# A mixture-of-experts stage with its first layer turned, its first weights streamed and its second layer split into fp32r products

### What is the reference?

```python
x = x + _L1_ffn_ref(_layernorm(x), router_w, w1, w2, expert_scale)

def _L1_ffn_ref(hidden_states, router_w, w1, w2, expert_scale):
    xf = hidden_states.reshape(-1, 256)                       # 4096 rows
    probs = softmax(xf @ router_w.T)                          # 8 experts
    top_w, top_idx = top_k(probs, 2)
    top_w = softmax(top_w)
    combine = sum(one_hot(top_idx, 8) * top_w[..., None], axis=1)
    h = silu(einsum('td,efd->tef', xf, w1))                   # 1024 hidden
    y = einsum('tef,edf->ted', h, w2) * expert_scale[None, :, None]
    return einsum('te,ted->td', combine, y)
```

### What does the change do?

- First layer: the weights are now stationary and the turned rows move (128 columns), so the hidden layer comes out turned, and the transposes of the hidden rows are gone. `w1` is no longer held in SBUF: SyncE loads the tile's expert, 1 MB, into one of two buffers as soon as the first layer of two tiles earlier is through.
- Second layer: hidden values and `w2` are each split into a high and a low fp32r part, and three fp32r products replace one float32 product. `w2` is split once, in the router's block (16 pieces, copied by ScalarE, subtracted by VectorE). For the hidden values ScalarE applies SiLU twice, to a rounded and an exact copy, and VectorE subtracts. There are two banks for the result.
- Scatters are issued one tile later in GpSimd's program. The number of tiles is 71 and no longer rounded up to 72.
- Router: comparisons have bfloat16 operands in another order of dimensions; the product with the block number moves from GpSimd to VectorE; the tile's expert is worked out ahead of that loop; the normalized rows go to the table before the shares; the statistics of the last normalization are in the router's block and no longer in one of their own.

```diff
-TILES += TILES % 2
+PAIRS = TILES // 2
+PIECES = 2 * FC
+HALF = HID // 2
...
+        def load_w1(sp, i, k):
+
+            e = sp.value_load(tile_off[0:1, bass.ds(2 * i + k, 1)], min_val=0, max_val=EXPERTS - 1)
+            sp.dma_start(w1[:, k, :, :], w["w1"][:, :, bass.ds(e * HID, HID)]).then_inc(w1_loaded[k], 16)
...
             @block.scalar
             def _(act):
+                def high_weights(which):
+                    for f in which:
+                        nc.scalar.copy(w2_piece(w2_high, f), w2_piece(w2_low, f)).then_inc(high_ready, 1)
+
+                w2_loads.wait(act)
+                high_weights(range(2))
+                statistics_scalar(nc, core, act, 6, slice(0, WINDOWS))
+                high_weights(range(2, 8))
...
+                    if c == 1:
+                        high_weights(range(8 + g, 9 + g))
...
+                for f in range(PIECES):
+                    dve.wait_ge(high_ready, f + 1)
+                    v.tensor_tensor(w2_piece(w2_low, f).bitcast(F32R), w2_piece(w2_low, f), w2_piece(w2_high, f), ALU.subtract).then_inc(low_ready, 1)
...
-                    size = [P, BATCH, TILES]
-                    v.tensor_tensor(same[:, j % 2 * BATCH:j % 2 * BATCH + BATCH, :], w["tile_no"][:, 0:TILES].unsqueeze(1).broadcast_to(size),
-                                    place_of(1, j).unsqueeze(2).broadcast_to(size), ALU.is_equal).then_inc(same_ready, 1)
...
+                    size = [P, TILES, BATCH]
+                    v.tensor_tensor(same[:, j % 2, :, :], w["tile_no16"][:, 0:TILES, :], place_of(1, j).broadcast_to(size), ALU.is_equal).then_inc(same_ready, 1)
+                    v.tensor_tensor(is_place[:, j % 4, :, :], w["tile_no16"][:], place_of(0, j).broadcast_to([P, P, BATCH]), ALU.is_equal).then_inc(is_place_ready, 1)
+                    dve.wait_ge(same_ready, j + 1)
+                    v.tensor_tensor(is_tile[:, j, 1, :, :], same[:, j % 2, :, :], w["block_no16"][:, j * BATCH:(j + 1) * BATCH].unsqueeze(1).broadcast_to(size),
+                                    ALU.mult).then_inc(far_ready, 1)
...
+            @block.sync
+            def _(sp):
+                with sp.Fori(1, PAIRS) as i:
+                    for k in range(2):
+                        sp.wait_ge(h_full, 4 * i + 2 * k - 2)
+                        load_w1(sp, i, k)
+                sp.wait_ge(h_full, 4 * PAIRS - 2)
+                load_w1(sp, PAIRS, 0)
...
                     for half in range(2):
...
-                        for c in range(DC):
-                            mm = nc.tensor.matmul(h_ps[half][:], rowsT[:, k % 2, c, :], w1[:, c, bass.ds(e * HID + half * 512, 512)], start=(c == 0), stop=(c == DC - 1))
+                        wait(pe, h_ready, 2 * t + half - 1)
+                        for f in range(4):
+                            for c in range(DC):
+                                at = half * HALF + f * P
+                                mm = nc.tensor.matmul(h_ps[half][:, f * P:(f + 1) * P], w1[:, k % 2, c, at:at + P], rowsT[:, k % 2, c, :],
+                                                      start=(c == 0), stop=(c == DC - 1))
                         mm.then_inc(h_full, 1)
...
                     for f in range(FC):
                         if f % 4 == 0:
-                            pe.wait_ge(hT_ready, 2 * t + f // 4 + 1)
-                        mm = nc.tensor.matmul(y_ps[:], hidT[:, f, :], w2[:, f, bass.ds(e * D, D)], start=(f == 0), stop=(f == FC - 1))
+                            pe.wait_ge(hid_ready, 2 * t + f // 4 + 1)
+                        at = bass.ds(e * D, D)
+                        for n, (h, v) in enumerate(((hid_high, w2_high[:, f, at]), (hid_low, w2_high[:, f, at]), (hid_high, w2_low[:, f, at].bitcast(F32R)))):
+                            mm = nc.tensor.matmul(y_ps[k % 2][:], h[:, k % 2, f, :], v, start=(f == 0 and n == 0), stop=(f == FC - 1 and n == 2))
                     mm.then_inc(y_full, 1)
 
-                def tile(i, k, first=False):
+                def tile(i, k, more):
                     hidden_layer(i, k)
-                    output_layer(i, k - 1, first)
-                    turn_rows(i, k + 1)
-                    turn_hidden(i, k)
+                    if more:
+                        turn_rows(i, k + 1)
+                    output_layer(i, k - 1)
...
+                        high = hid_high[:, k % 2, 4 * half:4 * half + 4, :].rearrange("p f t -> p (f t)")
+                        nc.scalar.activation(high, h_ps[half][:], ACT.Silu)
+                        wait(act, hid_ready, 2 * t + half - 1)
+                        nc.scalar.activation(hid[:, half, :], h_ps[half][:], ACT.Silu).then_inc(h_ready, 1)
```

More of the change, by code:

```diff
@@ L1080, with moe_blocks @@
 TILES = (WINDOWS * P * TOPK + EXPERTS * (P - 1)) // P
-TILES += TILES % 2
+PAIRS = TILES // 2
+PIECES = 2 * FC
+HALF = HID // 2
 ROW = D + EXPERTS
 BATCH = 8
-def moe_blocks(nc, core, w, loads, w1_loads, out):
+def moe_blocks(nc, core, w, loads, w2_loads, out):
     local = ExitStack()
@@ L1102, in moe_blocks, with w2_piece @@
         sums = out.rearrange("b p d -> (b p) d")
-        w1, w2 = w["w1"], sb("w2", [P, FC, EXPERTS * D])
-        w2_loads = Loads(core, "moe_w2")
-        w2_loads.add_parts(w2, w["w2"])
+        w2_low, w2_high = w["w2"], sb("w2_high", [P, FC, EXPERTS * D], F32R)
         take, put = sb("take", [P, TILES], U32), sb("put", [P, TILES], U32)
-        chosen = sb("chosen", [P, TILES, EXPERTS])
-        out_set = sem("out_set")
+        chosen_space = sb("chosen", [P, TILES + 1, EXPERTS])
+        chosen = chosen_space[:, 0:TILES, :]
+        out_set, high_ready, low_ready = sem("out_set"), sem("high_ready"), sem("low_ready")
         tile_off = sb("tile_off", [P, TILES], I32)
+        def w2_piece(t, f):
+            return t[:, f // 2, (f % 2) * EXPERTS * D // 2:(f % 2 + 1) * EXPERTS * D // 2]
+        w1 = core.x[:].rearrange("p b d -> p (b d)")[:, 0:2 * DC * HID].rearrange("p (k c h) -> p k c h", k=2, c=DC)
+        w1_loaded = [sem(f"w1_loaded{i}") for i in range(2)]
+        def load_w1(sp, i, k):
+            e = sp.value_load(tile_off[0:1, bass.ds(2 * i + k, 1)], min_val=0, max_val=EXPERTS - 1)
+            sp.dma_start(w1[:, k, :, :], w["w1"][:, :, bass.ds(e * HID, HID)]).then_inc(w1_loaded[k], 16)
         router = ExitStack()
@@ L1117, in rpsum @@
                 return router.enter_context(nc.psum_tensor(f"route_{n}", shape, F32))
[L1119 to L1120 removed]
+            xn = rsb("xn", [P, WINDOWS, D])
+            space = rsb("space", [P, 6 * WINDOWS * EXPERTS])
             shape = [P, WINDOWS, EXPERTS]
@@ L1126, in moe_blocks @@
             listed, empty, far = (space[:, 4 * per + k * TILES:4 * per + (k + 1) * TILES] for k in range(3))
-            spans = chosen[:].rearrange("p t e -> p (t e)")
+            spans = chosen_space[:].rearrange("p t e -> p (t e)")
             hot1, hot2 = (spans[:, k * per:(k + 1) * per].rearrange("p (b e) -> p b e", e=EXPERTS) for k in range(2))
+            share = space[:, 4 * per + 3 * TILES:5 * per + 3 * TILES].rearrange("p (b e) -> p b e", e=EXPERTS)
             hot = prob
@@ L1135, in moe_blocks @@
             slot_i = spans[:, 2 * per:2 * per + TOPK * WINDOWS].bitcast(I32).rearrange("p (k b) -> p k b", k=TOPK)
+            blocks = WINDOWS * TOPK
             halves = [run[1].rearrange("p b e -> p (b e)")[:, i * 4 * WINDOWS:(i + 1) * 4 * WINDOWS] for i in range(2)]
-            place_i, place = (t.rearrange("p (a k b) -> p a k b", a=2, k=TOPK) for t in (halves[0].bitcast(I32), halves[1]))
-            of_tile = t8.rearrange("p b e -> p (b e)")[:, 0:TILES]
-            blocks = WINDOWS * TOPK
+            place_i, place = (t.rearrange("p (a k b) -> p a k b", a=2, k=TOPK) for t in (halves[0].bitcast(I32), halves[1][:, 0:blocks].bitcast(BF16)))
             batches = blocks // BATCH
-            words = core.x[:].rearrange("p b d -> p (b d)")
+            words = xn[:].rearrange("p b d -> p (b d)")
             marks = [0, 4 * BATCH * P // 2]
[L1143 to L1147, removed]
+            marks += [marks[1] + blocks * TILES, marks[1] + blocks * TILES + BATCH * TILES]
+            is_place = words[:, marks[0]:marks[1]].bitcast(BF16).rearrange("p (r t n) -> p r t n", r=4, n=BATCH)
+            is_tile = words[:, marks[1]:marks[2]].bitcast(BF16).rearrange("p (j a t n) -> p j a t n", a=2, t=TILES, n=BATCH)
+            same = words[:, marks[2]:marks[3]].bitcast(BF16).rearrange("p (r t n) -> p r t n", r=2, n=BATCH)
+            over = words[:, marks[3]:marks[3] + TILES * EXPERTS].rearrange("p (t e) -> p t e", e=EXPERTS)
+            of_tile = words[:, marks[3] + TILES * EXPERTS:marks[3] + TILES * (EXPERTS + 1)]
             turned = [rpsum(f"turned{i}", [P, TOK]) for i in range(4)]
@@ L1169, in _ @@
                 sp.dma_start(out[WINDOWS], core.x[:, 0, :]).then_inc(out_set, 16)
-                w2_loads.start(sp)
+                at = table.rearrange("(b p) d -> p b d", p=P)
+                sp.wait_ge(xn_ready, WINDOWS)
```

(132 more changed lines are left out.)

101 lines of the change are left out of this document (26 added, 75 removed).

### What does the profiler show before the change?

How to read it: one execution, slowest core, us unless ns; L and a number is a source line. 1 busy time by engine, 2 the same in 40 slices (tenths; PEclk the granted TensorE clock), 3 DMA queues, 4 the chain that set the end, 5 groups by cost and what they waited for, 6 DMA issues and landing times. The chain is left out here.

```text
span 3058.7 us, 49410 instructions
## 1 busy us (share of the span) xinstructions
PE 2710.2 (89%) x15652; PEld 1825.4 (60%) x15653; DVE 1539.4 (50%) x3307; ACT 1178.3 (39%) x4438; POOL 882.7 (29%) x872
## 2 busy tenths in 40 slices
PE   6888879989989979999999997888898499999998
PEld 3555544545458866777767775444444266666666
DVE  5556566666653335445454445676777622222222
ACT  3343436566542224334433333565665211111111
POOL 2433424333232212112221122333232223333332
PEclk8989989999999989999999999999999699999999
DMA  4000000000000010000000000300001612221221
GB/s 163 0 0 0 0 21 11 20 11 10 10 1 0 0 32 1 0 0 0 0 0 0 0 0 13 139 8 8 15 8 34 194 28 33 31 31 31 32 33 28
DMA packets 60333, 72.43 MB, mean 24 GB/s; under 512 B 13553, under 2 KB 52337, under 8 KB 59761
## 3 DMA queue, kind: packets, MB, share of 16 engines
q0 software_dynamic: 16000, 27.57, 4.8%
q1 hardware_dynamic: 44272, 44.11, 4.5%
HBM read 53.57 MB, written 18.09 MB: 23 GB/s over the span
## 5 line engine op out<-in xcount | busy, mean ns | idle before, releaser
L648 ACT ACTIVATE l1a_probs<-l1a_score,l1a_negmax 128x144 f32<-128x144 f32 x512 | 187.7, 384 | 338.9 <-DVE l1a_negmax L783 338.9
L1536 ACT ACTIVATE tile_hid<-tile_h 128x512 f32<-128x512 f32 x144 | 86.0, 597 | 513.2 <-PE tile_h L1482 513.2
L1482 PE MATMUL tile_h<-moe_w,tile_rowsT 128*128 x576 | 268.9, 610 | 7.2 <-issue 5.9
L1504 PE MATMUL tile_y<-moe_w,tile_hidT 128*128 x1152 | 260.5, 379 | 0.6 <-DVE tile_hidT L1562 0.6
L1504 PEld LDWEIGHTS tile_y<-moe_w,tile_hidT 128*128 128x128 f32 x1152 | 218.8, 190 | 60.8 <-issue 34.8
L1569 DVE TENSOR_SCALAR tile_res<-tile_y,tile_share 128x256 f32<-128x256 f32 x72 | 34.8, 484 | 433.3 <-PE tile_y L1504 433.3
L1454 POOL DMA_INDIRECT out<-tile_res,moe_put x72 | 113.9, 1582 | 400.9 <-DVE tile_res L1569 400.9
L400 POOL TENSOR_TENSOR l1x_probs<-l1x_probs,l1x_rinv 128x512 f32<-128x512 f32 x128 | 133.2, 1040 | 300.7 <-DVE l1x_rinv L797 300.7
L648 ACT ACTIVATE l1x_probs<-l1x_score,l1x_negmax 128x128 f32<-128x128 f32 x512 | 181.0, 376 | 91.3 <-DVE l1x_negmax L783 91.3
L648 ACT ACTIVATE l0x_probs<-l0x_score,l0x_negmax 128x128 f32<-128x128 f32 x512 | 181.0, 376 | 89.7 <-DVE l0x_negmax L783 89.5
L398 POOL TENSOR_TENSOR l1a_mem_probs<-l1a_probs,l1a_rinv 128x64 f32<-128x64 f32 x128 | 37.5, 293 | 614.5 <-DVE l1a_rinv L799 614.3
(11 more groups left out here) (309 smaller groups left out, 6668.4 us busy)
## 6 DMA issues: line engine op xcount, KB each, us to landing
moe_w<-in_moe_w POOLq DMA_DIRECT2D x8, 1024.0 KB, 14.5
moe_w<-in_moe_w SPq DMA_DIRECT2D x8, 1024.0 KB, 12.3
moe_table<-route_xn SPq DMA_DIRECT2D x1, 4224.0 KB, 14.1
l0x_ctx<-in_ctx SPq DMA_DIRECT2D x8, 512.0 KB, 3.5
l1x_ctx<-in_ctx SPq DMA_DIRECT2D x8, 512.0 KB, 3.6
out<-x_res SPq DMA_DIRECT2D x1, 4096.0 KB, 14.2
x_res<-in_x SPq DMA_DIRECT2D x1, 3584.0 KB, 15.7
l0x_mask_words<-in_key_mask SPq DMA_DIRECT2D x8, 256.0 KB, 3.7
```

The costliest lines, as they stand in the source:

```text
L648: nc.scalar.activation(probs[:, s % held, n, :], score[s % ring][:, n, 0:keys], ACT.Exp, bias=negmax[:, s % held, n:n + 1], accum_out=rsum ...
L1482: mm = nc.tensor.matmul(h_ps[half][:], rowsT[:, k % 2, c, :], w1[:, c, bass.ds(e * HID + half * 512, 512)], start=(c == 0), stop=(c == DC ...
L1504: mm = nc.tensor.matmul(y_ps[:], hidT[:, f, :], w2[:, f, bass.ds(e * D, D)], start=(f == 0), stop=(f == FC - 1))
L1536: nc.scalar.activation(hid[:, half * 512:(half + 1) * 512], h_ps[half][:], ACT.Silu).then_inc(h_ready, 1)
```

### How long did it take before?

| what | value |
|---|---|
| profiled execution | 3060.47 us, span 3058.7 us, granted TensorE clock 0.96 |
| PE busy over the span | 2710.2 us (89%) |
| expert tiles (windows 2470 to 3050) | PE busy 572.38 of 580 us, clock 1.00; DMA share 0.21, 32 GB/s |
| window 2410 to 2440 (loop of comparisons) | DVE busy 29.31, PE 8.94, POOL 16.42 of 30 us |
| comparisons on DVE, L1384 and L1387 | 8 x 1582 ns and 8 x 1212 ns |
| product with block number on POOL, L1183 | 8 x 2052 ns |
| gather and scatter, issue to landing | 2.9 us and 3.8 us |
| `moe_w` loads of 1024 KB, issue to landing | 12.3 us (8 issued at once) |

### What was expected?

TensorE's work per tile was taken as the bound: 71 tiles of about 6.8 us, 483 us instead of 593, 110 us gone (85 if short passes are slower), plus 4 us from the router; predicted 2950 us, range 2922 to 2990.

### What happened to the run time?

New time over old: 0.9582, so faster.

The changed kernel takes 2933.61 us (median; 2931.32 to 2936.67), against 3061.09 us before: a ratio of 0.9582 (95% interval 0.957 to 0.9594), 127.5 us less. The profiled execution of the changed kernel has a span of 2929.7 us, 129.0 us under the span before.

What follows compares the result with a forecast made beforehand.

Steps and rivals of the forecast that it cites:

- TensorE sets the pace of a tile: Expert stage: TensorE works without a gap through tiles of 8.42 or 8.24 us; VectorE, ScalarE and scatters fit beside it.
- The turned first layer: Expert stage: eight transposes, 1.04 us a tile, go; 32 short passes take 3.5 to 3.8 us against 3.70.
- The split second layer: Expert stage: 24 fp32r products take 2.9 us in place of sixteen float32 passes in 3.62, 0.7 us less a tile.
- the tile's total: Expert stage: a tile takes about 6.8 us; 71 tibles make 483 us instead of 72 x 8.24 = 593.
- The stream of weights has bandwidth and time enough: Expert stage: 1 MB a tile at 3 us a load fits beside the scatters; each has about 10 us to land.
- The strongest rival of the prediction: Expert stage: contended loads take 15 us, two buffers give 9.3 us a tile, kernel about 3120 us; slower had 0.04.
- The router: Ahead of the tiles: bfloat16 shortens VectorE's 22 us loop by about 10, weight copies cost some 6; 4 us saved.

Runs made afterwards that it cites:

- both runs: Changed kernel with the list matmuls' moving operand laid in a row, 2945.14 us; the same with the stationary operand in a row too, 2975.34 us.

### Why was the prediction right, and where its terms were off?

- **TensorE sets the pace of a tile: right, and less TensorE work per tile is the main cause of the gain.** 8.33 us a tile became 6.65 us, 71 times (119 us), and one tile in 72 is no longer run (8.3 us); together they are the tile stage's 127.5 us. TensorE is busy for all of a stretch of 440 us in the changed stage. With the second layer alone put back to float32, 0.59 us more work a tile, the kernel took 2974.8 us, 41 us more. With the stream of weights left out it took 2933.5 us, no less than with it. The two put-backs, of the second layer and of the first (next point), account for 111 us. The tile that is gone is counted and not run apart, and some 8 us of the stage are not traced to a single edit.
- **The turned first layer removes the transposes of the hidden rows at about no price: right.** Forecast were 1.04 us a tile for the transposes and short passes that cost about what the long ones did. With the first layer alone put back, the kernel took 3004.0 us, 70 us more, and the tile about 7.6 us. The transposes with the way to the next first layer had taken 1.21 and 1.04 us in two tiles in a row, 1.13 on average. The short passes took 3.57 us against 3.53, within the 3.5 to 3.8 us forecast.
- **The split second layer: right in kind, somewhat over in size.** Forecast was 0.7 us a tile, from a row of 3.62 us for the old layer. That row's time runs on past the start of the next group; from start to start the old layer lasted 3.46 us and the new one 2.94. The layer gave 0.51 us, and 0.59 us a tile with the smaller gap ahead of it, 41 us in all. The Trainium skill, "FP8 and Floating Point Precision", section "TensorE Precision Notes", says that true float32 takes four passes through the array and that reduced float32 reads four bytes and truncates. The trace agrees in direction: a float32 product of 256 columns takes 0.43 us (two instructions of 0.216), an fp32r one 0.12, so three of the latter are cheaper than one of the former.
- **The step that missed in size is the tile's total.** The prediction put it at 6.8 us after and 8.24 us before, and so the gain at 110 us. Its own parts, 1.04 and 0.7 us off 8.24, come to 6.5; it gives no working for the 6.8. And 8.24 us was one tile, the shorter of two in a row (8.42 and 8.24), whose average is 8.33. Measured: 6.65 against 8.33 us. The parts themselves were close by errors that cancel: 1.74 us forecast, 1.68 measured, with the transposes a little under and the second layer over. The two readings of the total, 71 x 0.15 and 72 x 0.09, make 17 us, about what 2950 lay above 2934.
- **The stream of weights has bandwidth and time enough: right.** A load lands in 5.2 us, and about 9.7 us (two tiles less one first layer) are to be had, 8.7 after the delays at both ends. The strongest rival of the prediction was that loads under contention take 15 us and that two buffers then hold a tile to 9.3 us; it did not come at a DMA share of 0.72. With every load made twice the share was 0.94 at 317 GB/s, and the kernel took 3004.3 us. The rival's mechanism then showed: a pair of loads landed 9.5 us after its issue on average and 12.3 at most, and TensorE waited 31.7 us in a window of 400 for weights. The Trainium skill, "DMA: Bandwidth & Descriptors", section "Where 436 GB/s comes from", gives about 358 GB/s as what a core can have of HBM. The 317 GB/s of that run lie under it, and so do the 347 GB/s of the kernel before from 2384 to 2400 us, when its eight loads of 1 MB kept the DMA engines busy; a limit of exactly that size is not shown.
- **The router: forecast 4 us saved, measured 1.5.** The copies of weights on ScalarE put 4.7 us onto the way to the logits (6 forecast). A loop of about 22 us was to give 10. VectorE's part of it did: a batch takes 1.33 us in place of 2.76, which is 11 us over eight. But TensorE's 64 list matmuls, which the forecast had left out, now end last, and the loop gave 6.6 us, of which 1.3 are work that was moved ahead of it. The matmuls take 0.26 us each from start to start in place of 0.11 to 0.12, because they read the moving operand with a step of eight bfloat16 values (16 bytes): with that operand alone laid in a row they took 0.12 us again. The Trainium skill, "SBUF — State Buffer", section "Door 1: The DMA port swizzle", says that SBUF has lines of 16 bytes and that full bandwidth needs two or more hits on each. That agrees for the moving operand, where each value is on a line of its own; the stationary operand, read with the same step, cost nothing that showed. The same note gives eight bfloat16 values as how far one can step for free, and here the measurement decides against it: a step of eight doubled the time of a matmul.

### What carries over to other kernels?

Where one engine is busy without a gap, add up its work from start to start of the next part, over two or more turns of the loop, and take that sum as it stands. The time shown for a group of matmuls runs on past the start of the next group (3.62 us against 3.46 here), and one turn of the loop is not the average. Making the weights stationary and the rows moving yields the next layer's operand already turned, and with 128 columns a pass this was nearly free here. Weights that are read once per tile can be streamed from memory, which makes room in SBUF for split copies, if two things hold: tile time times bandwidth covers them, and all loads of a tile land within the time that the buffers give (5.2 of 8.7 us here; 9.5 with twice the loads, which held TensorE up). A layout that speeds up the engine that writes can slow the one that reads: cost both sides before choosing, since here either order had its price (0.14 us more per matmul, 64 times, or 2.2 us more per product on VectorE, eight times).

### What was not expected of the hardware?

- A stream of 1 MB every 6.65 us (197 GB/s with the gathers and scatters) left those at the same 2.9 and 3.8 us to landing as a DMA share of 0.21; only at a share of 0.94 did they go to 4.6 and 6.2 us.
- A step of 16 bytes in the moving operand of bfloat16 matmuls (142 columns, granted clock 0.50) took them from 0.11 to 0.12 us each to 0.26, from start to start; the same step in the stationary operand took nothing.
- VectorE writing bfloat16 with a large step took about 4.6 ns a value (1024 values in 4.69 us, 568 in 2.69 us), against 0.7 to 0.8 ns in a row (0.69 and 0.45 us). The steps were 256 and 284 bytes. ScalarE, writing 568 values with the step of 284 bytes, went from 0.77 to 2.78 us. Whether the two engines got in each other's way there was not tried apart, as both wrote with a step in both runs.
